# ALiBi attention, out-projection and capacity routing joined into one unrolled program

### What is the reference?

```python
# attention: 16 heads of 16, causal, ALiBi bias
attn = jnp.einsum('bhqd,bhkd->bhqk', q, k) / math.sqrt(HEAD_DIM)
attn = attn + alibi_bias(seq_len, N_HEADS)[None] + causal_mask(seq_len)[None, None]
attn = jax.nn.softmax(attn, axis=-1)
y = jnp.einsum('bhqk,bhkd->bhqd', attn, v)
x = x + jnp.einsum('bse,ed->bsd', y, W_o)
# routing on the layer norm of x: 8 experts, top 2, capacity C = 640 rows each
probs = jax.nn.softmax(xr @ Wg, axis=-1)
gate_vals, expert_idx = jax.lax.top_k(probs, K)
pos = jnp.sum((jnp.cumsum(oh, axis=0) - 1) * oh, axis=1)   # place within the expert, in token order
kept = pos < C
dispatched = xr[dispatch_mask.reshape(-1) % S].reshape(E, C, d)
h = jax.nn.relu(jnp.einsum('ecd,edf->ecf', dispatched, w1))
expert_out = jnp.einsum('ecf,efd->ecd', h, w2)
```

### What does the change do?

The three programs `alibi_attention`, `project_out` and `capacity_route` become one, `attend_and_route`, in which all 256 attention units are unrolled with constant waits. Between the steps of batch b+1 each engine does pieces of the out-projection, normalisation, logits, numbering and slots of batch b (`side`), and GpSimd scatters the batch's rows (8 indirect transfers). A running count per expert, `so_far`, carries the numbering from batch to batch. The last batch is projected, routed and scattered behind the attention. The pieces take turns in the PSUM bank that the queries, keys and turned-back mixes use. ScalarE computes the square root of the normalisation between exponentials. The scores with bias go straight into the buffer of the probabilities, the stores of `x` to the output and the splitting of the first expert's weights lie in the same program, the latter on GpSimd and in four pieces on ScalarE.

```diff
-def project_out(nc, name, x, ident, psum, mixes, chunks, w):
...
-def alibi_attention(nc, ident, banks, xT, v_all, w_qk, lo_rows, Y_all, ins):
+def attend_and_route(nc, x, ident, eps, banks, xT, v_all, w_qk, lo_rows, w_out, weights, dispatched, out, ins):
...
-        neg_scores = sb("neg_scores", [P, 8, S])
+        probs, probsT = sb("probs", [P, RING1, S]), sb("probsT", [P, RING1, S])
...
+        def steps(step, side):
+
+            for n in range(0, UNITS, 2):
+                G, at = n // GU, n % GU // 2
+                step(n, G, at)
+                if G >= NG:
+                    side(G // NG - 1, (G % NG, at))
...
+                for b in range(B):
+                    sp.wait_ge(x_added, 2 * b + 2)
+                    sp.dma_start(outv[:, token_tiles(b), :], x[:, token_tiles(b), :]).then_inc(x_stored, 16)
+                sp.wait_ge(x_stored, 16 * B)
...
+                def send_rows(b):
+                    if b >= 1:
+                        pool.wait_ge(sent, 16 * 2 * QT * b)
+                    pool.tensor_copy(rows[:, :, D], token[:, token_tiles(b)]).then_inc(made, 1)
+                    pool.wait_ge(made, 7 + b)
+                    pool.wait_ge(send_set, b + 1)
+                    for q in range(QT):
+                        for i in range(2):
+                            pool.indirect_dma_start(
+                                dispatched[:, :], bass.IndirectOffsetOnAxis(ap=send[:, i, b * QT + q:b * QT + q + 1], axis=0),
+                                rows[:, q, :], None, bounds_check=E1 * CAP - 1, oob_is_err=False).then_inc(sent, 16)
...
+                for n, (w, hi, lo) in enumerate(weights):
+                    pool.wait_ge(first_hi, 2 * n + 2)
+                    pool.tensor_tensor(lo[:, :, :], w[:, :, :], hi[:, :, :].bitcast(F32), ALU.subtract)
+                for G in range(NG, GROUPS):
+                    stage_values(G)
+                    if G in (NG + 6, 2 * NG + 6):
+                        send_rows((G - 10) // NG)
+                send_rows(2)
+                send_rows(3)
+                pool.wait_ge(sent, 16 * 2 * NT)
...
-                with pe.Fori(0, B) as b:
...
+                def step(n, G, at):
+                    turn_probs(n)
+                    turn_probs(n + 1)
+                    if n % HG == 0 and n + HG < UNITS:
+                        scores(n + HG)
+                    if n % HG and n > HG:
+                        mixes(n // HG - 1)
+                    if at == 2 and G > 0:
+                        b = G // NG - 1
+                        if b >= 0 and G % NG == 1:
+                            pe.wait_ge(x_added, 2 * b + 2)
+                        if b >= 0 and G % NG == 2:
+                            pe.wait_ge(logit_out, b + 1)
+                        if b >= 0 and G % NG == 3:
+                            pe.wait_ge(before_out, b + 1)
+                        turn_back(G - 1)
+                    if at == 3 and G + 1 < GROUPS:
+                        queries(G + 1)
+                    if at == 4 and G + 1 < GROUPS:
+                        keys_of(G + 1)
+                    if at == 6 and G >= NG and G + 1 < GROUPS:
+                        pe.wait_ge(k_out, G + 2)
+
+                def side(b, at):
+                    if at == (0, 6):
+                        turn_y(b, 0, ps_qk)
+                    if at == (0, 7):
+                        turn_y(b, 1, ps_qk)
+                    if at == (1, 0):
+                        project(b, 0, ps_qk)
+                    if at == (1, 1):
+                        project(b, 1, ps_qk)
+                    if at == (1, 6):
+                        turn_x(b, 0, ps_qk)
+                    if at == (1, 7):
+                        turn_x(b, 1, ps_qk)
+                    if at == (2, 0):
+                        route(b, ps_qk)
+                    if at == (2, 7):
+                        count(b, ps_qk)
+
+                queries(0)
+                keys_of(0)
+                scores(0)
+                steps(step, side)
+                mixes(UNITS // HG - 1)
+                turn_back(GROUPS - 1)
+                for h in range(2):
+                    turn_y(B - 1, h, ps_s[h])
+                for h in range(2):
+                    project(B - 1, h, ps_s[2 + h])
+                for h in range(2):
+                    turn_x(B - 1, h, ps_t[h])
+                route(B - 1, ps_yT)
+                count(B - 1, ps_s[0])
...
+                def root(b):
+                    act.wait_ge(averaged, (b + 1) * QT)
+                    if b >= 1:
+                        act.wait_ge(inverted, b)
+                    act.activation(std[:, :], meanvar[:, :, 1], ACT.Sqrt, bias=eps[:, 0:1]).then_inc(rooted, 1)
+
+                def exps_of_gates(b):
+                    act.wait_ge(moved, b + 1)
+                    act.activation(shifted[:, :, :], shifted[:, :, :], ACT.Exp).then_inc(gates_exped, 1)
...
+                    if at == (1, 4):
+                        root(b)
...
+                copy_mixes(GROUPS - 1)
+                act.activation(warm[:, :], eps[:, :], ACT.Sqrt)
+                for h in range(2):
+                    copy_y(B - 1, h, ps_s[h])
+                root(B - 1)
+                act.activation(warm[:, :], eps[:, :], ACT.Exp)
+                for h in range(2):
+                    copy_x(B - 1, h, ps_t[h])
+                exps_of_gates(B - 1)
...
+                    if n >= RING1:
+                        dve.wait_ge(turned, n - RING1 + 1)
...
+                def normalise(b):
+                    dve.wait_ge(rooted, b + 1)
+                    dve.reciprocal(rstd[:, :], std[:, :]).then_inc(inverted, 1)
+                    dve.wait_ge(inverted, b + 1)
+                    if b >= 1:
+                        dve.wait_ge(sent, 16 * 2 * QT * b)
+                    for q in range(QT):
+                        dve.tensor_scalar(rows[:, q, 0:D], x[:, b * QT + q, :], meanvar[:, q, 0:1],
+                                          rstd[:, q:q + 1], ALU.subtract, ALU.mult).then_inc(xn_done, 1)
...
+                    dve.wait_ge(coded, 7 * b + 3)
+                    for q in range(QT):
+                        t = b * QT + q
+                        m = dve.tensor_tensor(so_far[:, t + 1, :], so_far[:, t, :], both[:, t, :], ALU.add)
+                        m.then_inc(coded, 1)
+                        dve.wait_ge(coded, 7 * b + 4 + q)
+                    dve.sem_inc(both_done, 1)
...
+                def side(b, at):
+                    if at == (1, 0):
+                        add(b, 0, ps_qk)
+                    if at == (1, 1):
+                        add(b, 1, ps_qk)
+                    if at == (1, 3):
+                        statistics(b)
+                    if at == (1, 5):
+                        normalise(b)
+                    if at == (2, 0):
+                        take_logits(b, ps_qk)
+                    if at == (2, 1):
+                        highest(b)
+                    if at == (2, 3):
+                        number(b)
+                    if at == (2, 5):
+                        code(b)
+                    if at == (2, 6):
+                        gates(b)
+                    if at == (2, 7):
+                        place(b, ps_qk)
+                    if at == (3, 0):
+                        slots(b)
...
+                b = B - 1
+                norms(GROUPS - 1)
+                for h in range(2):
+                    add(b, h, ps_s[2 + h])
+                statistics(b)
+                normalise(b)
+                take_logits(b, ps_yT)
+                highest(b)
+                number(b)
+                code(b)
+                gates(b)
+                place(b, ps_s[0])
+                slots(b)
...
-def capacity_route(nc, x, ident, eps, banks, weights, dispatched, ins):
...
-                for g in range(B):
-                    sp.dma_start(outv[:, g * QT:(g + 1) * QT, :], x[:, g * QT:(g + 1) * QT, :]).then_inc(x_stored, 16)
...
-                pool.wait_ge(x_stored, 16 * B)
...
-            Y_all = sl("Y_all", [P, NT, NG, HG * HD1])
-            alibi_attention(nc, ident, banks, xT, v_all, w_qk, lo_rows, Y_all, ins)
-            project_out(nc, "out1", x, ident, psum, Y_all[:, :, :, :].rearrange("p t g k -> p t (g k)"), DC, w_out1)
...
-            capacity_route(nc, x, ident, eps, banks, weights, dispatched, ins)
-            capacity_experts(nc, x, ident, banks, weights, dispatched, out, ins)
+            attend_and_route(nc, x, ident, eps, banks, xT, v_all, w_qk, lo_rows, w_out1, weights, dispatched, out, ins)
+            capacity_experts(nc, ident, banks, weights, dispatched, out, ins)
```

More of the change, by code:

```diff
@@ L162, in tiles @@
[L162 to L180, removed]
@@ L1561, in alibi_attention @@
         mix = ps_qk.rearrange("p (n k) -> p n k", n=GU)
-        padded, v_staged = sem("padded"), sem("v_staged")
-        far, biased = sem("far"), sem("biased")
+        scale = 1.0 / float(np.sqrt(HD1))
+        w_g = sb("w_g", [P, DC, E1])
```

(230 more changed lines are left out.)

533 lines of the change are left out of this document (162 added, 371 removed).

### What does the profiler show before the change?

How to read it: one execution, slowest core, us unless ns; L and a number is a source line. 1 busy time by engine, 2 the same in 40 slices (tenths; PEclk the granted TensorE clock), 3 DMA queues, 4 the chain that set the end, 5 groups by cost and what they waited for, 6 DMA issues and landing times. The chain is left out here.

```text
span 2002.7 us, 33147 instructions
## 1 busy us (share of the span) xinstructions
PE 1762.6 (88%) x11482; PEld 1455.0 (73%) x11482; DVE 1117.2 (56%) x2706; ACT 886.6 (44%) x1872; POOL 738.8 (37%) x638
## 2 busy tenths in 40 slices
PE   6899999999997899999999999688888861499998
PEld 3678788788886788888888888454555451398987
DVE  4776677677777544444444445475675643235353
ACT  3666676667664322223232322275665621123231
POOL 2544545545543433343434443200000024245454
PEclk8899899999998899999999999798998975699999
DMA  6100000000001322222222211000000011434331
GB/s 195 55 1 2 1 1 2 1 2 1 2 2 57 88 87 82 87 83 87 82 87 82 88 59 37 0 2 1 1 0 1 0 43 52 158 88 112 88 98 21
DMA packets 87128, 96.95 MB, mean 48 GB/s; under 512 B 17728, under 2 KB 65217, under 8 KB 86985
## 3 DMA queue, kind: packets, MB, share of 16 engines
q1 hardware_dynamic: 72644, 83.26, 13.5%
q0 software_dynamic: 7296, 8.47, 2.1%
q10 hardware_dynamic: 7044, 3.43, 0.7%
HBM read 78.43 MB, written 17.47 MB: 48 GB/s over the span
## 5 line engine op out<-in xcount | busy, mean ns | idle before, releaser
L406 POOL TENSOR_TENSOR l_probs<-l_probs,l_inverses 128x512 f32<-128x512 f32 x256 | 260.7, 1040 | 296.6 <-DVE l_inverses L881 296.6
L1367 POOL TENSOR_TENSOR e_scaled<-e_gate,e_weight 128x512 f32<-128x512 f32 x132 | 170.9, 1295 | 344.6 <-ACT e_gate L1298 344.6
L1467 DVE TENSOR_TENSOR e_hidden<-psum,e_scaled 128x512 f32<-128x512 f32 x132 | 91.3, 692 | 318.4 <-POOL e_scaled L1367 318.2
L1298 ACT ACTIVATE e_gate<-psum 128x512 f32<-128x512 f32 x132 | 78.9, 598 | 401.9 <-PE psum L1179 401.9
L868 DVE TENSOR_REDUCE l_neg_max<-psum 128x2 f32<-128x1024 f32 x128 | 156.4, 1222 | 83.6 <-PE psum L566 83.1
L727 ACT ACTIVATE l_probs<-psum,l_neg_max 128x512 f32<-128x512 f32 x256 | 175.2, 698 | 0.6 <-DVE l_neg_max L868 0.6
L736 ACT CAST l_probsT_hi<-psum 128x512 fp32r<-128x512 f32 x256 | 139.4, 596 | 78.4 <-PE psum L574 78.2
L874 DVE TENSOR_TENSOR l_probsT_lo<-psum,l_probsT_hi 128x512 fp32r<-128x512 f32 x256 | 163.8, 675 | 11.5 <-ACT l_probsT_hi L736 11.4
L1179 PE MATMUL psum<-e_xT_hi,e_w_hi 128*128 128x512 f32 x528 | 166.6, 397 | 1.9 <-DVE e_hidden L1467 1.9
L1179 PE MATMUL psum<-e_xT_lo,e_w_hi 128*128 128x512 f32 x528 | 167.6, 399 | 0.0
L1179 PE MATMUL psum<-e_xT_hi,e_w_lo 128*128 128x512 f32 x528 | 165.9, 395 | 0.0
(11 more groups left out here) (291 smaller groups left out, 4236.6 us busy)
## 6 DMA issues: line engine op xcount, KB each, us to landing
e_weight<-comb_dram SPq DMA_DIRECT2D x264, 128.0 KB, 2.9
w<-in_w SPq DMA_DIRECT2D x16, 1024.0 KB, 5.8
e_w_raw<-in_w_gu SPq DMA_DIRECT2D x33, 256.0 KB, 3.3
dispatched_dram<-l_UT SPq DMA_DIRECT2D x8, 650.0 KB, 6.4
rows<-dispatched_dram SPq DMA_DIRECT2D x8, 650.0 KB, 8.4
e_w_raw<-in_w_d SPq DMA_DIRECT2D x33, 128.0 KB, 3.4
x<-in_hidden SPq DMA_DIRECT2D x4, 512.0 KB, 4.9
l_w_o<-in_w_o ACTq DMA_DIRECT2D x1, 2048.0 KB, 14.4
```

The source lines that it names most:

```text
L406: pool.tensor_tensor(probs[:, q, :], probs[:, q, :], inverses[:, k % 4, i:i + 1].to_broadcast([P, S]), ALU.mult).then_inc(scaled, 1)
L1367: pool.tensor_tensor(scaled[:, u, :], gate[:, u, :], weight[:, n % 4, :], ALU.mult).then_inc(scaled_done, 1)
```

### What were the times without the change?

| what | value |
| --- | --- |
| device time, median of 3 (lowest, highest) | 2005.71 us (2003.9, 2012.37) |
| the profiled execution: its time, its span | 2004.46 us, 2002.7 us |
| busy: PE, PEld, DVE, ACT, POOL | 1762.6, 1455.0, 1117.2, 886.6, 738.8 us |
| mean granted TensorE clock, share of full speed | 0.933 |

### Did it help?

Change in run time: -4.0%.

The changed kernel takes 1926.76 us (median of 4, 1920.15 to 1933.18) against 2005.85 us: the ratio is 0.960, with a 95% interval of 0.9559 to 0.9642. The profiled execution has a span of 1927.8 us against 2002.7, so 74.9 us less.

What follows compares the result with a forecast made beforehand. Three programs in a row were taken to set the time, with TensorE busy 64 of 78 us per attention batch. Hiding three batches (-84), unrolling (-23) and side pieces (+33) gave -74: 1932 us, between 1908 and 1958.

Steps and rivals of the forecast that it cites:

- The part behind the attention: From attention's end to the experts' first row tile: three of four batches hidden, 46 us instead of 130, so -84 us.
- its terms, 22, 13 and 10 us: Last batch behind attention: chain about 14 us plus small VectorE instructions about 8; eight transfers about 13; first rows' return 10.
- The loop's boundaries: Attention's loop over batches: drain and refill cost some 8 us each; unrolled, three of them go, -23 us.
- What the pieces cost the attention: Side work added to attention three times, on TensorE, VectorE and ScalarE: about 11 us a batch, +33 us.
- 11 us a batch: Shown cost in attention: TensorE 8 us, VectorE about 9 of 27 idle, a square root between ScalarE's exponentials.
- The strongest way to be slower: Side pieces wait in one shared PSUM bank, stalling 12 later groups 12 us each: attention +144, 2043 us; slower 0.02.

### Why was the prediction right, and which terms missed?

**Main cause.** The kernel became 79 us faster (2005.85 to 1926.76 us), and less than half of this is the interleaving. With the same unrolled program, but the projection, normalisation, numbering and scatter of all four batches behind the attention, the kernel took 1960.4 us. So laying the pieces of three batches between the attention's steps is worth 34 us in the medians, and 27 in the profiled executions (spans of 1954.7 and 1927.8 us); executions of one of these kernels lie up to 13 us apart. The rest, 43 to 46 us in the medians, needs no interleaving with the attention. In the profiled executions it is 48.0 us: 31.3 of attention (313.2 to 281.9), from unrolling the loop over the batches and running through its boundaries, 15.4 of a shorter part behind it (129.9 to 114.5 for all four batches), and about 1 elsewhere. What makes that part shorter was not separated; the trace shows that one batch's transfers go out there beside the next batch's projection, where the kernel before sends all 32 at the end.

**The part behind the attention: predicted 130 to 46 us, measured 129.9 to 40.0.** Right in kind. The prediction left one batch's chain, its transfers and the wait for the first rows there; its terms, 22, 13 and 10 us, make 45 and not 46. The last batch's chain took 19.8 us to its slots where 22 were estimated. The eight transfers took 10.8 (1633.2 to 1643.9) where 13 were: the first two of the kernel before cost GpSimd 2.30 and 1.68 us, this batch's first 0.98. The first batch's first cost 1.22, with none sent before it in this program, so earlier transfers explain little of that; the rest stays open. The last step took 9.4 where 10 were. But the 89.9 us are not what interleaving alone does: without it the four chains took 114.5 us, so it hid 74.5.

**The loop's boundaries: predicted 23 us, measured 23.5, and the attention without pieces shrank by 31.3.** The size was right, and the mechanism in part: the prediction named the drain and refill of the loop, and more than half goes with the loop itself. A group is 16 of the attention's units, and an ordinary one took 17.3 us; the groups across the three boundaries of batches took 8.3, 6.9 and 8.3 us more, and none of that is left when the 256 units run through. With the loop merely unrolled and every engine's order kept, the kernel took 1988.4 us and a boundary still cost 3.0 us. So 8.9 of the 23.5 belong to the drain in program order and 14.6 to the loop, most likely to its branch: behind it VectorE stood 2.8 us for nothing but issue, and TensorE's clock was 0.80 over the first of these groups (0.92 with the loop unrolled). The prediction missed a further 5.9 us: the last pass through the loop also computed queries and keys of a next batch that nobody used. From the last needed query piece to the end it took 28.9 us, and 22.9 in the kernel without pieces, which leaves them out; no run left them out alone. The remaining 2 us are ordinary groups, 17.2 instead of 17.3 us, and rounding.

**What the pieces cost the attention: predicted 33 us, measured 45.5.** This is the mis-sized term. The pieces are an earlier batch's projection, normalisation and numbering, laid between the steps of the next. The prediction counted TensorE's work and named the square root only in passing, inside 11 us a batch; the batches cost 17.1, 15.1 and 13.3. The square root is the reason: with it replaced by an exponential the kernel took 1910.1 us, 16.6 less, and the three groups that hold it fell by 17.3 us together, from 27.2, 25.5 and 22.9 to 19.4 each. What then remains, 45.5 - 17.3 = 28.2 us or 9.4 a batch, is under the 11 predicted. The chain of it is read in one trace: ScalarE loads a table at 1397.26, takes the root, loads the other table at 1398.87 and has its next exponential only at 1400.16; TensorE, which transposes those exponentials, stands 2.87 us, and 0.72 without the square root. The granted clock is then 0.75 over the group, a mix of the levels of 1.2 and 2.4 GHz, and four transposes that take 0.66 us in the run without the square root, at clock 1.00, take 1.11. The stand was the same in all three batches of the changed kernel (2.87, 2.86 and 2.87 us), but the groups lost 7.8, 6.0 and 3.5 us, with clocks of 0.75, 0.80 and 0.93: the loss beyond the stand goes with the clock. Two table loads in one group of each of three batches, in an otherwise plain attention, cost 11.1 us in the trace, so the loads do it by themselves for the larger part; the other 6 us come only together with the pieces, and why was not separated.

The Trainium skill, on its page "ScalarE: Activation LUTs" (What ACT_TABLE_LOAD costs), gives a load about 1283 ns, and the trace agrees with 1.28 us. It adds a drain of about 1380 ns to every switch; here the load began within 0.02 us of the instruction before it ending, and root and two loads together took 2.89 us, so no such drain shows, and the measured time decides. On "TensorE: Matmul & The Clock Gate" (Part 1: The HAM clock gate) it says that the array's default is the halved clock and that activity lifts it; the fall from 1.00 to 0.75 over the group with a stand of 2.9 us agrees with that.

**The strongest way to be slower did not come.** The prediction's slower kernel had pieces that wait on each other in one shared PSUM bank and stall every group, at 12 us for each of 12 groups. The three groups of a batch that hold pieces cost 3.5, 8.0 and 3.7 us on average over the three batches, and the group in which six of eight transfers of a batch go out costs nothing (17.2 us). The 12 groups together cost 45.5 us and not 144.

**The sum.** Predicted -84 - 23 + 33 = -74. Measured, in the profiled executions: -89.9 behind the attention, -31.3 + 48.1 within it (2.6 of the 48.1 in its first group, ahead of all pieces) and -1.8 outside both, together -74.9; the medians differ by 79.1. So that 1932 us met 1926.8 was in part luck: the two gains were 14 us too small, the cost was 15 us too small, and they nearly cancelled.

### What carries over to other kernels?

Before work is laid between the steps of a busy stage, measure the same program with the work behind it: here less than half of the gain was the interleaving, and unrolling one loop gave 15 us by itself. What a piece costs is not only its busy time but also how long it makes the engine at the limit stand: here a ScalarE function of another table between exponentials was the dearest piece, and its two loads, 2.6 us, cost up to 7.8. The hardware loop around this pipelined body cost 7 to 8 us at every turn, which showed in the spacing of one repeated instruction and not in the busy shares.

### What did the runs show of the hardware?

With a stand of TensorE of 2.9 us, in a stage at clock 1.00, the granted clock was between 0.75 and 0.93 over the 23 to 27 us of the group, and not the same each time; with 0.7 us of stand at the same place it stayed at 1.00. Behind a loop's branch VectorE waited 2.83, 2.67 and 2.72 us for nothing but issue. A table load of ScalarE took 1.28 us and began within 0.02 us of the end of the instruction before it. Six indirect transfers, issued at 1.28 us each beside the attention, made 57 GB/s in its group and did not lengthen it (17.2 us); the first two indirect transfers of the scatter cost GpSimd 2.30 and 1.68 us in the kernel before; in the changed one the first of the first batch cost 1.22 us and the first of the last batch 0.98.
